# Four chained cross-attentions: neighbouring steps of the engines' tables exchanged

## What was changed

Six tables get another order in places; the steps in them are the same ones. The three tables of the prologue stay, and no other code changes. Lines that begin with - are of before, with + of after.

```diff
 PE_ORDER = """
...
-    S2.0-3 V2.1 V3.1 Q2.1 V0.0-1 Mn.0-1 T2.0 S2.4-7 T2.1 Mm.0-1 K3.1 A2.0-1 cT.0-1 T2.2 nT.0-1 T2.3 A2.2 S0.0-1 AT2.0
-    S0.2-3 A2.3 K1.0 O2.0 AT2.1 T0.0-1 S0.4-7 T0.2-3 O2.1 S3.0 A0.0-2 S3.1 A0.3 T0.4-7 T3.0 K1.1 T3.1 XN.0-1 A0.4-7 PV.0-1
-    Q1.0
+    S2.0-3 V2.1 Q2.1 V3.1 V0.0-1 Mn.0-1 T2.0 S2.4-7 T2.1 Mm.0-1 K3.1 A2.0-1 cT.0-1 T2.2 nT.0-1 T2.3 A2.2 S0.0-1 AT2.0
+    S0.2-3 A2.3 K1.0 O2.0 AT2.1 T0.0-1 S0.4-7 T0.2-3 O2.1 S3.0 A0.0-1 S3.1 A0.2-3 T0.4-7 XN.0-1 T3.0 K1.1 T3.1 A0.4-7
+    PV.0-1 Q1.0
 ACT_ORDER = """
-    SC.0 V1.0 V2.0 Q1.1 X1.0-3 V3.0 T1.0 X1.4 T1.1 X1.5-7 V1.1 AT1.0 K3.0 T1.2-3 H.2 K2.0 AT1.1 K2.1 Q2.0 H.3 xT.0-1 V2.1
-    X2.0-1 V3.1 X2.2 Q2.1 X2.3 Mn.0-1 T2.0-1 Mm.0 X2.4-5 Mm.1 K3.1 X2.6-7 cT.0 T2.2 cT.1 nT.0-1 T2.3 AT2.0 X0.0-3 K1.0
-    AT2.1 T0.0-1 X0.4-6 T0.2-3 X3.0 X0.7 T0.4 X3.1 H.0 T3.0 T0.5-7 T3.1 K1.1 XN.0-1 Q1.0 H.1
+    V1.0 V2.0 Q1.1 X1.0-3 V3.0 SC.0 T1.0 X1.4 T1.1 X1.5-7 V1.1 AT1.0 K3.0 T1.2-3 H.2 K2.0 AT1.1 K2.1 Q2.0 H.3 xT.0-1 V2.1
+    X2.0-1 Q2.1 V3.1 X2.2-3 Mn.0-1 T2.0-1 Mm.0 X2.4-5 K3.1 Mm.1 X2.6-7 cT.0 T2.2 cT.1 nT.0-1 T2.3 AT2.0 X0.0-3 K1.0 AT2.1
+    T0.0-1 X0.4 T0.2 X0.5-6 T0.3 X3.0 X0.7 T0.4 X3.1 T0.5-6 H.0 T3.0 T0.7 T3.1 XN.0-1 K1.1 Q1.0 H.1
 DVE_ORDER = """
-    ST.0 S1.0-7 ST.1 A1.0-1 AT1.0 ST.2-3 MV.0 O1.0 A1.2 L.2 A1.3 AT1.1 O1.1 L.3 S2.0-3 V0.0-1 Mn.0-1 S2.4-7 Mm.0-1 A2.0-1
-    cT.0-1 nT.0-1 A2.2 S0.0-2 AT2.0 S0.3 A2.3 O2.0 AT2.1 S0.4-7 O2.1 S3.0 A0.1 A0.3 S3.1 X3.0 L.0 X3.1 A0.5 A0.7 PV.0-1
-    L.1
+    S1.0-7 ST.0 A1.0-1 ST.1 AT1.0 ST.2-3 MV.0 O1.0 L.2 A1.2-3 AT1.1 O1.1 L.3 S2.0-3 V0.0-1 Mn.0-1 S2.4-7 Mm.0-1 A2.0-1
+    cT.0-1 nT.0-1 A2.2 S0.0-2 AT2.0 S0.3 A2.3 O2.0 AT2.1 S0.4-7 O2.1 S3.0 A0.1 S3.1 A0.3 L.0 X3.0-1 A0.5 A0.7 PV.0-1 L.1
 PE_TAIL = """
-    V2.0 S1.0-3 Q1.1 V1.0 S1.4-7 V3.0 T1.0-1 A1.0 V1.1 A1.1 T1.2 AT1.0 T1.3 K2.0 O1.0 A1.2-3 K2.1 AT1.1 Q2.0 O1.1 S2.0-3
-    V2.1 K3.0 Q2.1 S2.4-7 T2.0-1 K3.1 A2.0-1 T2.2-3 AT2.0 A2.2-3 O2.0 AT2.1 V3.1 O2.1 S3.0-1 T3.0 XN.0-1 T3.1 PV.0-1
+    V2.0 S1.0-3 V1.0 Q1.1 V3.0 S1.4-7 T1.0-1 A1.0 V1.1 A1.1 T1.2-3 AT1.0 K2.0 O1.0 A1.2-3 K2.1 AT1.1 Q2.0 O1.1 S2.0-3 V2.1
+    K3.0 Q2.1 S2.4-7 T2.0-1 K3.1 A2.0-1 T2.2-3 AT2.0 A2.2-3 O2.0 AT2.1 V3.1 O2.1 S3.0-1 XN.0-1 T3.0-1 PV.0-1
 ACT_TAIL = """
-    V2.0 Q1.1 X1.0-1 V1.0 X1.2-3 SC.0 V3.0 T1.0 X1.4 T1.1 X1.5-7 V1.1 T1.2 AT1.0 T1.3 K2.0 H.2 AT1.1 K2.1 Q2.0 H.3 V2.1
-    X2.0-1 Q2.1 X2.2 K3.0 X2.3 T2.0-1 X2.4-7 K3.1 T2.2-3 AT2.0-1 V3.1 X3.0-1 T3.0-1 XN.0-1
+    V2.0 X1.0 V1.0 Q1.1 X1.1-3 V3.0 SC.0 T1.0 X1.4 T1.1 X1.5-7 V1.1 AT1.0 T1.2-3 H.2 K2.0 AT1.1 K2.1 Q2.0 H.3 V2.1 X2.0-1
+    Q2.1 X2.2 K3.0 X2.3 T2.0-1 X2.4-7 K3.1 T2.2-3 AT2.0-1 V3.1 X3.0-1 T3.0-1 XN.0-1
 DVE_TAIL = """
-    S1.0-7 A1.0-1 AT1.0 O1.0 A1.2-3 L.2 AT1.1 O1.1 L.3 S2.0-7 A2.0-1 AT2.0 A2.2-3 O2.0 AT2.1 O2.1 S3.0-1 X3.0-1 PV.0-1
+    S1.0-7 A1.0-1 AT1.0 O1.0 A1.2-3 L.2 AT1.1 O1.1 S2.0 L.3 S2.1-7 A2.0-1 AT2.0 A2.2-3 O2.0 AT2.1 O2.1 S3.0-1 X3.0-1
+    PV.0-1
```

## What the kernel has to compute

```python
def L0(x, c):            # over 64 channels, 256 positions
    Mn, Mm = Wn @ inorm(x) + bn, Wm @ inorm(c) + bm
    A = softmax(Mn.T @ Mm)
    return Wo @ ((Wl @ c + bl) @ A.T) + bo + x
def L12(x, c, mask):     # 16 heads of 16
    a = layer_norm(c) * gamma + beta
    q, k, v = x @ Wq.T, a @ Wk.T, a @ Wv.T
    return x + tanh(gate) * (softmax(mask(q @ k.T / 4)) @ v) @ Wo.T
def L3(x, c):            # one head of 256
    return x + alpha * (softmax((x @ w_q.T) @ (c @ w_k.T).T / 16) @ (c @ w_v.T)) @ w_o.T
y = L3(L12(L12(L0(x, c), c, mask), c, mask), c)
```

## Baseline

| | before |
|---|---|
| median of 3 runs | 593.76 us |
| the profiled execution, its own time | 593.59 us |
| its span in the profile | 591.8 us |
| PE busy | 560.3 us (95%) |
| weight loads of PE (PEld) busy | 495.5 us (84%) |
| VectorE (DVE) busy | 474.2 us (80%) |
| ScalarE (ACT) busy | 463.7 us (78%) |
| GpSimd (POOL) busy | 121.2 us (20%) |
| PE busy in the stretch 150 to 220 us | 68.90 us |
| PE busy in the stretch 560 to 592 us | 23.91 us |
| mean granted clock of PE | 0.996 |

### One profiled run, no edit

How to read it: one execution, slowest core, us unless ns; L and a number is a source line. 1 busy time by engine, 2 the same in 40 slices (tenths; PEclk the granted TensorE clock), 3 DMA queues, 4 the chain that set the end, 5 groups by cost and what they waited for, 6 DMA issues and landing times.

```text
span 591.8 us, 26515 instructions
## 1 busy us (share of the span) xinstructions
PE 560.3 (95%) x11087; PEld 495.5 (84%) x11087; DVE 474.2 (80%) x1063; ACT 463.7 (78%) x961; POOL 121.2 (20%) x138
## 2 busy tenths in 40 slices
PE   2899999999999999999999999999999999999986
PEld 2689888988898898988888888988889888888875
DVE  4798879796997869888798969878797878878475
ACT  2686879877897869877797878969788787978582
POOL 8510070104210070102501061100701034000000
PEclk9999999999999999999999999999999999999989
DMA  9320002010021000210020100210011100000001
GB/s 219 111 77 2 4 2 77 5 38 2 3 79 37 2 2 5 77 38 2 2 79 2 39 2 2 79 39 2 2 29 52 38 2 3 2 9 32 2 3 37
DMA packets 18273, 18.36 MB, mean 31 GB/s; under 512 B 1552, under 2 KB 18064, under 8 KB 18176
## 3 DMA queue, kind: packets, MB, share of 16 engines
q1 hardware_dynamic: 17072, 16.19, 9.2%
q0 software_dynamic: 768, 0.45, 0.5%
q10 hardware_dynamic: 336, 0.20, 0.2%
HBM read 12.63 MB, written 4.19 MB: 28 GB/s over the span
## 4 chain that ended last, share of the span: by engine, by line
PE 75%; ACT 12%; DVE 6%; issue 4%; DMA 1%; POOL 1%; DVEq 0%; ACTq 0%; POOLq 0%
PE psum L388 13%; PE psum L678 11%; PE psum L732 11%; PE psum L390 10%; PE psum L389 10%; ACT work L859 5%; PE psum L725 5%; PE psum L645 4%; ACT v L808 3%; PE psum L658 3%; PE psum L453 2%; PE psum L468 2%; PE psum L525 2%; PE psum L557 1%; DMA scratch<-in_L_xattn_Wl_dram 1%
## 5 line engine op out<-in xcount | busy, mean ns | idle before, releaser
L1036 DVE TENSOR_TENSOR shifted<-psum,negmax 128x512 f32<-128x512 f32 x128 | 88.5, 692 | 5.2
L1032 DVE TENSOR_REDUCE negmax<-psum 128x8 f32<-128x512 f32 x128 | 87.2, 682 | 1.6 <-PE psum L658 1.6
L873 ACT ACTIVATE work<-psum,group_mask 128x512 f32<-128x512 f32 x128 | 80.3, 697 | 8.9 <-PE psum L678 8.3
L859 ACT ACTIVATE work<-shifted 128x512 f32<-128x512 f32 x128 | 75.9, 631 | 1.8 <-DVE shifted L1036 0.5
L678 PEld LDWEIGHTS psum<-const,work 64*128 64x128 f32 x1536 | 56.3, 141 | 20.9 <-ACT work L859 11.6
L678 PE MATMUL psum<-const,work 64*128 64x64 f32 x1536 | 64.9, 228 | 9.0 <-ACT work L859 6.2
L732 PEld LDWEIGHTS psum<-v,work 128*64 128x64 f32 x2048 | 63.1, 138 | 8.2 <-issue 3.0
L732 PE MATMUL psum<-v,work 128*64 128x34 f32 x2048 | 67.7, 225 | 1.3 <-ACT work L873 1.3
L808 ACT ACTIVATE v<-psum 64x256 f32<-64x256 f32 x128 | 49.7, 388 | 19.5 <-PE psum L390 18.4
L854 ACT ACTIVATE work<-psum,negmax 128x256 f32<-128x256 f32 x128 | 49.9, 483 | 5.1 <-DVE negmax L1028 5.0
L1238 POOL TENSOR_SCALAR var_eps<-mean_var 128x8 f32<-128x8 f32 x8 | 2.0, 248 | 228.7 <-DVE mean_var L1094 228.7
(11 more groups left out here) (187 smaller groups left out, 1534.8 us busy)
## 6 DMA issues: line engine op xcount, KB each, us to landing
x_raw<-in_x_dram SPq DMA_DIRECT2D x8, 512.0 KB, 4.3
c_raw<-in_ctx_dram SPq DMA_DIRECT2D x8, 512.0 KB, 5.4
out_dram<-attn SPq DMA_DIRECT2D x16, 256.0 KB, 2.2
kbd<-in_L_xattn_Wq_dram SPq DMA_DIRECT2D x2, 256.0 KB, 8.8
kbd<-in_L_xattn_Wk_dram SPq DMA_DIRECT2D x2, 256.0 KB, 9.3
kbd<-in_L_xattn_Wv_dram SPq DMA_DIRECT2D x2, 256.0 KB, 10.0
kbd<-in_L_xattn_Wo_dram SPq DMA_DIRECT2D x2, 256.0 KB, 11.3
mrow_u<-in_mask_dram SPq DMA_DIRECT2D x7, 64.0 KB, 4.9
```

The costliest lines, as they stand in the source:

```text
L859: act.activation(probs[:, exp_row(g, l, i, last), :], shifted[:, i % 4, :], ACT.Exp).then_inc(exps, 1)
L873: act.activation(probsT[:, at, :], o[:], ACT.Copy, scale=group_mask[:, 2 * i + c:2 * i + c + 1]).then_inc(free, 1)
L1032: dve.tensor_reduce(negmax[:, i % 2, :], sv, AX_X, ALU.max, negate=True).then_inc(rowmax, 1)
L1036: dve.tensor_tensor(shifted[:, i % 4, :].rearrange("t (j k) -> t j k", k=C), sv, negmax[:, i % 2, :].unsqueeze(2).broadcast_to([P, NJ, C]) ...
```

## Expected

The prediction took the tensor engine to be the bound, busy 560.3 of 591.8 us. It summed 593.8 + 1.0 (AT1.1's delay) - 0.4 (last group) = 594.4, rounded down to 594.3 us, range 592.6 to 595.5.

## Timing with the edit

The edit hardly moved the run time (-0.37%).

| | before | after |
|---|---|---|
| median (10 runs each) | 594.27 us | 591.70 us (590.20 to 593.78) |
| ratio after / before | | 0.9963, 95% interval 0.9948 to 0.9978 |
| the profiled execution, its own time | 593.59 us | 592.65 us |
| its span in the profile | 591.8 us | 590.8 us |
| PE / PEld busy | 560.3 / 495.5 us | 559.5 / 494.9 us |

A forecast was written before the change was run, and what follows sets the result against it.

The forecast's parts named there:

- It can only win waits of PE, or make new ones: Whole kernel: the diff removes and adds no instruction, so only PE's waits could change; no size of its own.
- lie where PE has no wait: Repeated groups, moves around S3.1, XN and K1.1: PE does not wait there, so no gain was given.
- the known wait: PE's transposes held by ScalarE's exponentials, 3.8 us in 350 us (five groups); none of it expected back.
- L.2 ahead of A1.2 delays AT1.1 by 0.15 us a group: Repeated groups, VectorE: L.2 must wait for H.2, A1.3 ends later, and AT1.1 starts about 0.15 us later.
- 7 x 0.15 = +1.0 us: Repeated groups: PE follows in order, so AT1.1's delay was counted in full in all 7 groups, +1.0 us.
- The last group gives 0.4 us, from S2.0 ahead of L.3: Last group, VectorE: scores gain about 0.6 us, PE's 1.07 us wait shrinks, some 0.4 us reach the end.
- The strongest way to a faster kernel: AT1.1 loses nothing, ScalarE's reordered evictions win 2.7 us over seven groups, last group 0.4: 590.7 us; faster by over 0.2%: 0.18.

## Review

### Why the prediction was wrong

The prediction was 594.3 us, a range of 592.6 to 595.5 and no measurable change as the likeliest; measured were 591.7 us against 594.27, ratio 0.9963 (0.9948 to 0.9978). The main cause is twofold. In each of the seven repeated groups the 64-row transposes of the state (XN) now join the 64-row transposes of layer 0's probabilities (T0.7), which saves one passage between kinds of matmul: 0.16 us a group, 1.1 us in seven. In the last group the new tables save 1.12 us: 0.76 in layer 1, up to its weighted sums A1.2, and 0.37 at PE's wait for the scores of layer 2.

- **"It can only win waits of PE, or make new ones", and the moves around S3.1, XN and K1.1 "lie where PE has no wait", hence no gain.** This step failed, and it was the miss in the repeated part. It was right that PE had no wait there and that the known wait stays: it sums to 3.8 us in 350 us before and after. But a passage between kinds of matmul costs time without being a wait. From T0.4 to A0.4 it took 3.57 us with XN between T3.1 and A0.4, and 3.41 us with XN behind T0.7. XN's move on PE and ScalarE with S3.1's on PE and VectorE, put alone into the kernel before, shortened a group from 68.36 to 68.20 us.
- **L.2 ahead of A1.2 delays AT1.1 by 0.15 us a group, and what follows on PE follows.** L.2 is the low part of the state on VectorE, AT1.1 the transposes of the attention's output that read A1.3. The delay was right, 0.13 us by the traces of before and after and 0.10 us with L.2 put back. Its worth was not: the step that failed is 7 x 0.15 = +1.0 us. At T2.0, 12 us on, 0.03 us was left. With L.2 put back alone a group took 68.18 instead of 68.21 us, so the cost is 0.2 us. T2.0 waits for ScalarE with either order, but that wait took up only 0.02 us (0.25 us before, 0.23 after). Most of the delay was gone before it, 0.05 us within the two steps behind AT1.1, with no wait of PE in the rows; what took it up stays open.
- **The last group gives 0.4 us, from S2.0 ahead of L.3.** This term was right in mechanism and size: with the new tables PE's wait at S2.4-7 (the second half of layer 2's scores) went from 1.06 us, for VectorE, to 0.69 us, for ScalarE, and the 0.37 us reached the end (read from the two traces; this move was not run by itself). The step that failed is that nothing else in the last group was given a worth. From its first matmul to the last stores it took 55.18 us with the new tables and 56.30 with the old ones, both at full clock, and 0.76 of these 1.12 us were there at A1.2, ahead of S2.0. Of them 0.32 are there at V1.1, where PE waited 0.18 us for VectorE with the old tables and not with the new ones, and 0.44 come from T1.2 (the third step of layer 1's transposes) to A1.2. With only T1.2, AT1.0 and T1.3 back in the old order on PE and ScalarE, the last group took 56.20 us and A1.2 started 1.03 us later: 0.33 were lost before K2.0, and most of the rest as O1.0 waited 0.49 us for the low part of AT1.0. With the old tables as a whole O1.0 had no such wait and A1.2 came 0.76 us later, so these moves go with the others in layer 1; how the 0.76 us divide among them was not run apart.
- **The strongest way to a faster kernel.** It named the right side with a wrong mechanism, waits on ScalarE's exponentials taken back, which stayed at 3.8 us, and a size of 3.1 us that was near by accident.

The sum with what the traces showed: 7 x 0.15 = 1.05 us in the repeated part, the saved passage less the cost of L.2, and 1.12 us in the last group make 2.2 us. The ratio says 2.2 us of 594.27 us as well, with an interval of 1.3 to 3.1, so the agreement to a tenth is partly luck. With the new tables in one part alone the ratios were 0.9988 for the repeated part and 0.9990 for the last group, 0.7 and 0.6 us, less than this and within their intervals. The seven times 0.15 us is carried over from two groups in the middle; the whole repeated part differed by over 1 us between profiles with the same tables.

### What to carry to other kernels

Where an engine is busy 95% of the time and waits for almost nothing, look at the passages: take the start of one step to the start of the next for each neighbouring pair of kinds, and group the steps of one kind. An exchange of fills on the engine that fills the banks also changes which bank follows which, so the tables of the engines that empty them have to be moved along: the same move of XN won 0.16 us a group with its partners in ScalarE's and VectorE's tables and lost 0.80 us a group alone. A delay on the bound engine is to be followed down the trace before it is multiplied by the number of groups. And a step put back alone measures the mixture that it makes, not its share of the gain: compare the starts of steps at several points with both whole tables.

### What the runs showed of the hardware

- One passage more between 64-row transposes (64*128), 128-row matmuls (128*128) and 128*64 ones, three instead of two, cost PE about 0.16 us with no idle time in PE's rows of the timeline.
- TensorE's clock was halved for a short stretch in the last group in both profiles, at different places: the granted clock was 0.76 in the mean between 565 and 572 us before (0.50, which is 1.2 GHz, from 567.5 to 570), and 0.72 between 541 and 547 us after (0.50 from 542.5 to 545.5). PE had waited 1.07 and 0.77 us shortly before the first, and 0.50 and 0.84 us before the second; the profiles with one part alone have waits of these sizes at the same steps with the clock at full speed, so the waits alone don't explain it, and the cause stays open. The rows below are of before and of after (columns: window, length, PE busy, PEld, DVE, ACT, POOL, clock, DMA share, GB/s). With such a stretch the last group took 56.95 us before and 56.63 us after, against 56.30 and 55.18 us with the same tables at full clock: the stretch cost 0.65 and 1.45 us and hid most of the gain, which is why the runs with one part alone were needed.

```profile
565.00:572.00 7.00, 6.08 (x126) 5.04 (x128) 6.45 (x11) 5.48 (x10) 0.00 (x0) 0.76 0.01 4
```

```profile
541.00:547.00 6.00, 5.17 (x76) 4.97 (x76) 4.08 (x8) 4.98 (x11) 0.00 (x0) 0.72 0.01 3
```
